# A fused attention and feed-forward kernel: another order of work in the first quad of the projections

## The edit

In the first quad only:

- TensorE does half of K's first group (12 matmuls), then the turns of x 0 and 1, then the other half, then the turns of x 2 and 3; K's second group follows undivided.
- ScalarE splits x 0 and 1 ahead of weight pieces 8 to 11, and x 2 and 3 ahead of pieces 12 to 15.
- VectorE makes the low parts of all four contexts; GpSimd no longer makes the fourth. The counts in TensorE's waits follow from that.
- VectorE normalises x 2 and 3 ahead of piece 8; it splits x 0 and 1 ahead of piece 8 and x 2 and 3 ahead of piece 10, and drains V's two banks last.

```diff
@@ tensor_program, project
                 if mm_of_group == 0:
                     if i.at(0):
-                        pe.wait_ge(*((g.c_lo_first, b + 1) if b < 3 else (g.c_lo, 1)))
+                        pe.wait_ge(g.c_lo_first, b + 1)
                     else:
-                        need(pe, g.c_lo, i.n * QUAD + b - 2)
+                        need(pe, g.c_lo, i.n * QUAD - QUAD + b + 1)
@@ tensor_program, projection
             project(i, s, 0, 2 * GROUP_MM)
-        elif i.at(0) and s < FIRST_Q:
-            for b in (2 * (s - FIRST_K), 2 * (s - FIRST_K) + 1):
-                turn_first_x(b)
-            project(i, s, 0, GROUP_MM)
+        elif i.at(0) and s == FIRST_K:
+            for half in range(2):
+                project(i, s, half * GROUP_MM // 2, GROUP_MM // 2)
+                for b in (2 * half, 2 * half + 1):
+                    turn_first_x(b)
         else:
             project(i, s, 0, GROUP_MM)
@@ scalar_program
     for w in range(4, 8):
         split_w(w)
+    first_x_high(0)
+    first_x_high(1)
     for w in range(8, 12):
         split_w(w)
-    first_x_high(0)
-    first_x_high(1)
-    split_w(12)
-    split_w(13)
     first_x_high(2)
     first_x_high(3)
-    split_w(14)
-    split_w(15)
+    for w in range(12, 16):
+        split_w(w)
     projection_loop(act, projection)
@@ vector_program
     context_low(1)
     context_low(2)
+    context_low(3)
     split_w(4)
     split_w(6)
     row_stats(first, 0)
@@
     for b in (2, 3):
         before_variance(first, b)
         variance(first, b)
-    split_w(8)
     first_norm(2)
     first_norm(3)
-    split_w(10)
     first_x_low(0)
     first_x_low(1)
+    split_w(8)
+    first_x_low(2)
+    first_x_low(3)
+    split_w(10)
     drain_low(first, 0)
     drain_low(first, 1)
-    first_x_low(2)
-    first_x_low(3)
     projection_loop(dve, projection)
@@ gpsimd_program
     for w in (1, 3):
         split_w(w)
-    context_low(Step(0), 3)
     for w in (5, 7):
         split_w(w)
```

## The computation

```python
# x, ctx: (32, 128, 1024) f32
n = layernorm(x)
Q, K, V = n @ Wq + bq, ctx @ Wk + bk, ctx @ Wv + bv      # 1024, 256 and 256 wide
y = softmax(Q K^T / sqrt(32)) V                          # per head
x = x + tanh(g_xattn) * (y @ Wo + bo)
h = layernorm(x)
x = x + tanh(g_ffn) * (h @ weight^T + bias + lora(h))    # adapter by batch
```

## Where the time went without the edit

| | |
|---|---|
| time, median of 3 runs | 1649.0 us (1648.87 to 1649.79) |
| time of the profiled execution | 1650.85 us |
| its span in the trace | 1649.1 us |
| mean granted TensorE clock | 0.995 of full speed |
| busy: TensorE matmul (PE) | 1604.1 us, 97% |
| busy: VectorE (DVE) | 1034.0 us, 63% |
| busy: ScalarE (ACT) | 760.6 us, 46% |
| busy: GpSimd (POOL) | 761.1 us, 46% |

### Its profile

The page is one execution under the profiler, slowest core; times in us unless marked ns, Lnnn a source line. Parts: engine busy times, 40 slices in busy tenths (PEclk is TensorE's granted clock), DMA queues, the critical chain, the costliest instruction groups (busy, mean ns, idle before and its releaser), DMA issues.

```text
span 1649.1 us, 29337 instructions
## 1 busy us (share of the span) xinstructions
PE 1604.1 (97%) x9056; PEld 1297.7 (79%) x9056; DVE 1034.0 (63%) x1886; ACT 760.6 (46%) x2653; POOL 761.1 (46%) x601
## 2 busy tenths in 40 slices
PE   6999999999999999999999999999988999999998
PEld 5888888888888767777777777777766878778777
DVE  7454355466454466666666666666677676676664
ACT  4212222222123667777777777777762333323332
POOL 5303113023031455555555555555557657667575
PEclk9999999999999999999999999999999999999999
DMA  8767768878797675555555555555641222122121
GB/s 291 205 194 186 201 191 222 249 211 237 216 226 212 166 193 153 153 153 153 153 153 153 153 153 153 153 153 153 199 162 58 78 76 102 55 98 87 66 102 51
DMA packets 206549, 260.47 MB, mean 158 GB/s; under 512 B 18241, under 2 KB 159169, under 8 KB 206498
## 3 DMA queue, kind: packets, MB, share of 16 engines
q1 hardware_dynamic: 206498, 259.81, 55.7%
HBM read 175.85 MB, written 83.91 MB: 158 GB/s over the span
## 4 chain that ended last, share of the span: by engine, by line
PE 78%; POOL 7%; DVE 7%; issue 5%; ACT 1%; DMA 1%; POOLq 0%; DVEq 0%; SPq 0%; ACTq 0%
PE bank L706 31%; PE bank L765 21%; PE bank L730 7%; PE bank L844 7%; PE bank L719 6%; PE bank L746 4%; POOL x L1631 3%; POOL a_full L1617 3%; DVE a_op_lo L1403 2%; DVE stats L1370 1%; PE bank L801 1%; DVE parts L1412 1%; PE bank L860 1%; DMA cT_raw<-in_ctx 1%; POOL w_op_lo L1537 0%
## 5 line engine op out<-in xcount | busy, mean ns | idle before, releaser
L978 ACT ACTIVATE probs<-bank,neg_max 128x128 f32<-128x128 f32 x1024 | 361.9, 365 | 182.8 <-DVE neg_max L1284 182.8
L1564 POOL TENSOR_TENSOR probs<-probs,inv_sum 128x512 f32<-128x512 f32 x256 | 266.2, 1040 | 375.0 <-DVE inv_sum L1290 375.0
L1281 DVE TENSOR_REDUCE row_max<-bank 128x4 f32<-128x512 f32 x256 | 175.8, 687 | 107.3 <-PE bank L719 107.3
L978 ACT ACTIVATION_READ_ACCUMULATOR probs<-bank,neg_max 128x1 f32 x1024 | 207.8, 203 | 0.0
L1631 POOL TENSOR_TENSOR x<-x,parts 128x512 f32<-128x512 f32 x128 | 176.5, 1400 | 58.1 <-ACT parts L1061 51.9
L706 PE MATMUL bank<-xT_hi,wq_hi 128*128 128x512 f32 x512 | 200.5, 392 | 0.0
L706 PE MATMUL bank<-xT_lo,wq_hi 128*128 128x512 f32 x512 | 199.6, 390 | 0.0
L706 PE MATMUL bank<-xT_hi,wq_lo 128*128 128x512 f32 x512 | 199.3, 389 | 0.0
L730 PEld LDWEIGHTS bank<-ident,probs 128*128 128x128 f32 x1024 | 120.3, 140 | 82.9 <-issue 33.0
L844 PE MATMUL bank<-w_op_hi,a_op_hi 128*128 128x512 f32 x448 | 181.1, 404 | 3.5 <-POOL w_op_lo L1537 2.7
L844 PE MATMUL bank<-w_op_lo,a_op_hi 128*128 128x512 f32 x448 | 176.2, 393 | 0.0
(11 more groups left out here) (120 smaller groups left out, 3482.5 us busy)
## 6 DMA issues: line engine op xcount, KB each, us to landing
q_stack<-queries SPq DMA_DIRECT2D x96, 512.0 KB, 6.8
cT_raw<-in_ctx SPq DMA_DIRECT2D x32, 512.0 KB, 6.4
x_nat<-in_x SPq DMA_DIRECT2D x32, 512.0 KB, 6.6
queries<-ring_hi SPq DMA_DIRECT2D x64, 256.0 KB, 3.0
queries<-ring_lo SPq DMA_DIRECT2D x64, 256.0 KB, 3.8
x_in<-in_x SPq DMA_DIRECT2D x32, 512.0 KB, 8.8
attended<-x_out SPq DMA_DIRECT2D x32, 512.0 KB, 8.1
x<-attended SPq DMA_DIRECT2D x32, 512.0 KB, 3.8
```

The costliest lines, as they stand in the source:

```text
L978: ins = nc.scalar.activation(m.probs[s % 4][:, j, :], m.score_ps[s % 2][:, j * P:(j + 1) * P], ACT.Exp, bias=m.neg_max[:, s, j:j + 1], sca ...
L1281: nc.vector.tensor_reduce(m.row_max[:, s, :], m.score_ps[s % 2][:, :].rearrange("p (g k) -> p g k", g=GROUPS), AX_X, ALU.max).then_inc(g.r ...
L1564: nc.gpsimd.tensor_tensor(m.probs[s % 4][:, :, :], m.probs[s % 4][:, :, :], m.inv_sum[:, s, :].unsqueeze(2).broadcast_to([P, GROUPS, P]), ...
```

## On the chip

New time over old: 0.9970, so close to no change.

| | before | after |
|---|---|---|
| time, median of 7 runs each | 1648.87 us (1648.21 to 1649.79) | 1643.19 us (1642.52 to 1647.1) |
| ratio, with 95% interval | | 0.9970 (0.9958 to 0.9981) |
| time of the profiled execution | 1650.85 us | 1647.1 us |
| its span | 1649.1 us | 1645.3 us |

A forecast was written before the change was run, and what follows sets the result against it. TensorE was taken to bound the kernel. Gains of 2.3 us (first wait), 2.3 us (second wait) and 1 us (faster turns) sum to 5.6 us, Q beginning near 40.4 instead of 45.99; forecast 1643.5 us, range 1640.8 to 1647.8.

The forecast's parts named there:

- TensorE bounds the kernel: Whole kernel: TensorE is busy 97% of the span, so first-quad idle time reaches the end almost whole.
- The second wait: TensorE's 4.34 us for the low part of x before the second turns: 2.3 us gained, some 2 us idle left.
- faster turns: TensorE's second turns in the first quad: about 2 us again instead of 3.24 after a shorter wait, 1 us more gained.
- The first wait: TensorE's 2.83 us for the norm of x before the first turns: filled by half of K's first group, 2.3 us gained.
- The context on VectorE: VectorE in the first quad: splitting a fourth context may put the norms of x up to 0.7 us later.
- Pieces 8 and 10 and the drains: VectorE's work now ahead of Q: if both pieces take 3.4 us, Q begins near 43 and 3 us are left.
- the way to a slower kernel: Slow pieces, and TensorE's clock low through K's second group: Q near 48.5, 1652 us; slower by over 0.2%: chance 0.05.
- Nothing later has less slack: Later projections: the first-quad gain reaches the end provided nothing there has less slack than it; no size given.

## Looking back

### Why the prediction came out right, and where its steps did not

The main cause: in the kernel before, VectorE made the low parts of two pieces of Q's weight in front of the low parts of x, for which TensorE stood idle 4.34 us. Putting x first on ScalarE and VectorE took that wait away. With this part alone the kernel has a ratio to before of 0.9972 (0.9962 to 0.9982), with the whole change 0.9970; with this part undone and the rest kept it is 1.0002 (0.9993 to 1.0011). With this part alone Q began at 39.32 us instead of 45.99: besides the wait, the low clock behind it was gone (granted clock 1.00 from 36 to 41 us instead of 0.66, and 7.21 us from the second turns to Q instead of 8.89).

- **TensorE bounds the kernel, and what it idles in the first quad reaches the end.** This held: ScalarE's first drain of Q starts 4.43 us earlier, and so does its last, 500 us later; at the end of the profiled execution 3.8 us are left.
- **The second wait: 2.3 us gained, 2 us left, and 1 us from faster turns.** The mechanism was right and the size too small. The wait of 4.34 us is gone altogether in the trace of the changed kernel, as the two norms ahead of it, which the prediction took for slow (3.62 us before), take 1.70; the turns then take 2.26 us instead of 3.24, the 1 us that was counted. In two variants of it (the fourth context back on GpSimd; V's drains ahead of piece 10), whose norms ended 1.0 to 1.4 us later, 1.14 and 1.15 us of it stayed.
- **The first wait: 2.3 us gained by half a group of K.** This term failed. The wait of 2.83 us is gone from its place, but with TensorE's order undone the ratio is 0.9963 (0.9949 to 0.9977), no worse than with the whole change. A term of 2.3 us would leave 2.7 of the 5.0 us, a ratio of 0.9984, which lies outside that interval. A wait filled there came back as one of 2.69 us ahead of Q, since Q's start hangs on VectorE: on the drain of V's first bank, which now stands behind a weight piece of 3.39 us. With TensorE's old order, the context on GpSimd, and the first wait still 2.60 us long, Q began at 39.32 us; in the changed kernel at 39.82.
- **The context on VectorE puts the norms of x up to 0.7 us later.** The sign was wrong: they ended at 24.2 us in the changed kernel, 1.8 us earlier than the 26.0 of before, and at 24.1 to 26.0 in the four other traces with the context on VectorE, in none of them clearly later than before. Beside GpSimd's context split VectorE's two pieces of K took 4.18 us; without it 2.38, in the other four traces up to 3.49. With the context back on GpSimd they took 4.19 us again. It made no difference that the time shows: the ratio was 0.9967 (0.9955 to 0.9979).
- **Pieces 8 and 10 and the drains stand against the gain.** This was named and not put into the sum. Should both pieces take 3.4 us, Q was to begin near 43; they took 3.11 and 3.39, and Q began at 39.82, since the low parts of x were begun at 27.95 us instead of 35.68. The pieces and drains measured 2.69 us of waiting, and TensorE's clock fell to half in Q's first group behind that wait, which gave back another 1.7 us in the profiled run. With the drains put ahead of piece 10 both were gone, and Q's first group ended 3.5 us earlier. The drop of the clock in a new gap was forecast as the way to a slower kernel; it came, for some 3 us in Q's first group and not through K's second.
- **Nothing later has less slack.** The prediction made its sum hang on this, and it fails just beyond the gain that was made. With the drains first, the time was no better (ratio 0.9967): in the second quad TensorE waited 2.54 us for x 2 and 3, whose moments (the statistics for the norm) were queued behind two loads of x. With these moments loaded first as well, that wait was gone and the ratio was 0.9955 (0.9942 to 0.9969). With the context back on GpSimd, too, Q began earlier (38.37 us) and 1.95 us were lost at the same place. In the profile of the changed kernel x 2 and 3 are ready 2.5 us before Q of the second quad needs them. That slack is not a fixed number: with the order on ScalarE and VectorE alone a lead of 6.67 us at Q's first drain was still there at its last.

So the total, 5.6 us forecast and 5.7 measured, agrees partly by luck: the term of the second wait was too small, that of the first wait was not there, and a new wait ahead of Q, left out of the sum, took part of the rest. That Q began at 39.82 us where 40.4 was forecast rests on the same errors.

The Trainium skill's page "SBUF — State Buffer", section "SBUF: two separate sides", says that VectorE and GpSimd share one pair of ports under an exclusive lock that one instruction holds to its end, and that a VectorE operation with two inputs in SBUF needs it against a GpSimd operation that reads SBUF. The traces agree: in the changed kernel a piece of Q's weight took VectorE 1.21 us with GpSimd idle (at 41.60 us) and 3.11 and 3.39 us beside GpSimd's pieces, while the split of x, which reads one input from PSUM, took 2.47 us for its four instructions beside GpSimd and 2.48 where GpSimd was idle for most of it.

What stays open: the runs of the changed kernel spread over 4.6 us, those of the kernel before, measured beside them, over 1.6. In the execution that took 1647.1 us the trace shows one stretch of low clock in Q's first group, which took 1.7 us, and one in attention, across which the lead fell by 0.6 us. What the runs at 1643 us have otherwise was not seen, as they have no trace. Why the clock fell behind some waits and not behind others stays open too.

### What to carry to other kernels

Before an idle stretch of the bounding engine is filled, follow what sets its next start: work pulled into a wait moves the wait on if another engine's chain ends at the same time as before. Here the chain was VectorE's, and what counted was the order in which it served TensorE: first what TensorE needs next, and the weights for later behind it. A gain at the start is worth no more than the slack of the next stage's data, so look for the load that ends just ahead of it.

### What the runs showed of the hardware

- Similar waits of TensorE left its clock in different ways: after 2.83 us idle (the kernel before) and 2.60 us (the order on ScalarE and VectorE alone) the turns took 1.97 and 1.96 us, at full clock; after 2.92 us (the changed kernel with TensorE's order undone) they took 3.67 us, and the granted clock was 0.57 from 24 to 32 us; after 2.69 us in the changed kernel it fell about 1.5 us into the matmuls that followed. In the second quad it was 0.76 from 105 to 112 us behind a wait of 1.95 us (the context back on GpSimd), and 1.00 behind one of 2.54 us (V's drains ahead of piece 10).
- The same weight piece on VectorE, piece 10, began at 35.77 us in the changed kernel and at 35.86 with the context back on GpSimd. It took 3.39 us where GpSimd was in the middle of its pieces (29.97 to 41.40 us), and 1.21 us where it fell into a gap of 0.33 us between two of them (35.82 to 36.15).
